# Layer 2 attention: softmax maxima returned in two pieces, a variable lead, causal masks in half-row products

## What was changed

Group order: the pairs of diagonal tiles are (0,2), (3,4), (6,7) in place of (2,3), (4,6), (0,7), so that tiles 0 to 3 are complete after the first groups. For the first and the last set the maxima return in two pieces (query half 0, query half 1), each with its own reduction, transpose and split, and 12 smaller DMAs where a whole set has 6. The constant lead of 1.3 sets becomes a function of the progress of the outputs: 0.45 sets at the start, 1.16 at 0.25, 2.2 at 1 (a lead of 1.2), from there one for one up to output 6, then 7.5 at output 7 and all maxima at 7.2. Each mask of a group, two products over 128 rows, becomes four products over 64 rows.

```diff
--- before.py
+++ after.py
@@ -49,7 +49,6 @@
 NSLOT = 2 * NTOK // P
 NPASS = NSLOT + NE - 1
 NBUF, QBUF, XBUF = 3, 6, 16
-LEAD = 1.3
 NOWHERE = 1 << 20
 ROUND = 1.5 * 2.0 ** 23
 
@@ -1531,7 +1530,7 @@
         max_mm, max_out, mx_step = sem("l2_maxmm"), sem("l2_maxout"), sem("l2_mx")
         sc_mm, exped, masked, pv_mm = sem("l2_scmm"), sem("l2_exp"), sem("l2_masked"), sem("l2_pv")
         oT_copy, oT_tr = sem("l2_oT"), sem("l2_oTtr")
-        CONST, STACKED, MAXROW, SPILLED, MX, MP = 6, 18 * 16, 6 * 16, 6 * 16, 1, 6
+        CONST, STACKED, SPILLED, MX, MP = 6, 18 * 16, 6 * 16, 1, 6
         V0, WO = NT // 2, 0
         PER_S = sum((qc + 1) * TPC for qc in range(CPB))
 
@@ -1555,12 +1554,35 @@
 
 
 
-        GROUPS = [("first", 1), ("all", 2, 1, 0), ("diagonals", 2, 3), ("heads", 3, 1, 0, 384, 0), ("heads", 3, 1, 0, 384, 1),
+        GROUPS = [("first", 1), ("diagonals", 0, 2), ("all", 2, 1, 0), ("heads", 3, 1, 0, 384, 0), ("heads", 3, 1, 0, 384, 1),
+                  ("diagonals", 3, 4),
                   ("heads", 4, 1, 0, 512, 0), ("heads", 4, 1, 0, 512, 1),
                   ("heads", 5, 1, 0, 512, 0), ("heads", 5, 1, 0, 512, 1), ("tail", 5),
-                  ("heads", 6, 1, 0, 512, 0), ("heads", 6, 1, 0, 512, 1), ("all", 6, 2, 512), ("diagonals", 4, 6),
-                  ("heads", 7, 1, 0, 512, 0), ("heads", 7, 1, 0, 512, 1), ("heads", 7, 2, 512, 384, 0), ("heads", 7, 2, 512, 384, 1),
-                  ("diagonals", 0, 7)]
+                  ("heads", 6, 1, 0, 512, 0), ("heads", 6, 1, 0, 512, 1), ("all", 6, 2, 512), ("diagonals", 6, 7),
+                  ("heads", 7, 1, 0, 512, 0), ("heads", 7, 1, 0, 512, 1), ("heads", 7, 2, 512, 384, 0), ("heads", 7, 2, 512, 384, 1)]
+
+
+
+        GROUP_Q0 = 6
+        pieces = lambda s: [0, 1] if s in (0, NSET - 1) else [None]
+        all_rows = [(s, piece) for s in range(NSET) for piece in pieces(s)]
+        row_nr = {row: r for r, row in enumerate(all_rows)}
+        row_tiles = lambda piece: slice(0, TPB) if piece is None else slice(piece * TPC, (piece + 1) * TPC)
+        row_dmas = lambda piece: 6 if piece is None else 6 * SLOTS
+        row_count = lambda piece: HG * TPB if piece is None else HG * TPC
+
+        def rows_landed(s, piece):
+
+            n = sum(row_dmas(p_) for s_, p_ in all_rows[:row_nr[s, piece] + 1] if s_ % NB3 == s % NB3)
+            return max_row[s % NB3], 16 * n
+
+        def lead(at):
+
+            knots = [(0.0, 0.45), (0.25, 1.16), (1.0, 2.2), (NSET - 2.0, NSET - 0.8), (NSET - 1.0, NSET - 0.5), (NSET - 0.8, NSET)]
+            for (a0, m0), (a1, m1) in zip(knots, knots[1:]):
+                if at < a1:
+                    return m0 + (m1 - m0) * (at - a0) / (a1 - a0)
+            return NSET + 1
 
         def order():
 
@@ -1571,9 +1593,11 @@
                 for i, group in enumerate(GROUPS):
                     yield ("max", s, group), s + (i + 1) / len(GROUPS)
                     if s > 0 and i == 1:
-                        yield ("rows", s - 1), s + (i + 1) / len(GROUPS)
+                        yield ("rows", s - 1, pieces(s - 1)[-1]), s + (i + 1) / len(GROUPS)
+                    if len(pieces(s)) > 1 and i == GROUP_Q0 + 1:
+                        yield ("rows", s, 0), s + (i + 1) / len(GROUPS)
                 if s == NSET - 1:
-                    yield ("rows", s), s + 1
+                    yield ("rows", s, pieces(s)[-1]), s + 1
                 yield None, None
 
             def outputs(s):
@@ -1607,7 +1631,7 @@
             at_max, at_out, s_max, s_out = 0.0, 0.0, 0, 0
             gen_max, gen_out = maxima(0), None
             while s_out < NSET:
-                if s_max < NSET and at_max < (at_out if gen_out else s_out) + LEAD:
+                if s_max < NSET and at_max < lead(at_out if gen_out else s_out):
                     step, at = next(gen_max)
                     if at is None:
                         s_max += 1
@@ -1632,6 +1656,10 @@
             yield ("project", NCH - 1)
 
         steps = list(order())
+        for n, step in enumerate(steps):
+            if step[0] == "score":
+                s, qc = step[1], step[2]
+                assert ("rows", s, qc if len(pieces(s)) > 1 else None) in steps[:n]
 
 
         bank_user = []
@@ -1683,9 +1711,13 @@
 
                 def masks(blocks):
 
-                    for half in range(2):
-                        out = ps[:, b0 + half, :].rearrange("p (u n) -> p u n", n=P)[:, 0:HG:blocks, :]
-                        pe.matmul(out, idb[:], tri[:].unsqueeze(1).to_broadcast([P, HG // blocks, P]), start=True, stop=False)
+                    for q64 in range(2):
+                        for half in range(2):
+                            rows = slice(half * HALF, (half + 1) * HALF)
+                            out = ps[:, b0 + half, :].rearrange("p (u n) -> p u n", n=P)[:, 0:HG:blocks, :]
+                            pe.matmul(out, idb[rows, q64, :],
+                                      tri[rows, q64, :].unsqueeze(1).to_broadcast([HALF, HG // blocks, P]),
+                                      start=q64 == 0, stop=False)
 
                 pe.wait_ge(stacked[i], STACKED * (s // NB3 + 1))
                 if n >= 2:
@@ -1719,14 +1751,15 @@
                     maxima(n_max, s, step[2])
                     n_max += 1
                 elif kind == "rows":
-                    pe.wait_ge(mx_step, MP * s + MX)
+                    r, n = row_nr[s, step[2]], row_count(step[2])
+                    pe.wait_ge(mx_step, MP * r + MX)
                     pe.wait_ge(max_out, n_max - 1)
-                    pe.transpose(ps[0:HG * TPB, n_max % 2 * 2, 0:P], mx[:, s % 2, :], ident[:]).then_inc(max_mm, 1)
+                    pe.transpose(ps[0:n, n_max % 2 * 2, 0:P], mx[:, r % 2, 0:n], ident[:]).then_inc(max_mm, 1)
                     n_max += 1
                 elif kind == "score":
                     _, _, qc, kt, h, q0, width = step
                     i = s % NB3
-                    pe.wait_ge(max_row[i], MAXROW * (s // NB3 + 1))
+                    pe.wait_ge(*rows_landed(s, qc if len(pieces(s)) > 1 else None))
                     if n_sc >= 3:
                         pe.wait_ge(*bank_user[n_sc - 3])
                     rows = slice(h % 2 * HALF, h % 2 * HALF + R + 3)
@@ -1858,7 +1891,7 @@
                     dst, src = mxp[:, z, part_, slot::SLOTS, t], ps[:, b0:b0 + 2, 0:width]
                 dv.wait_ge(max_mm, n + 1)
                 if s >= 2:
-                    dv.wait_ge(mx_step, MP * (s - 2) + MX)
+                    dv.wait_ge(mx_step, MP * row_nr[s - 2, pieces(s - 2)[-1]] + MX)
                 dv.tensor_reduce(dst, src, AX_X, ALU.max).then_inc(max_out, 1)
 
             n_max, n_bank = 0, 0
@@ -1873,20 +1906,24 @@
                     n_max += 1
                     max_done[s] = n_max
                 elif kind == "rows":
+                    piece = step[2]
+                    r, n, tiles = row_nr[s, piece], row_count(piece), row_tiles(piece)
+                    rest = mxT[0:n, :]
                     dv.wait_ge(max_out, max_done[s])
-                    dv.tensor_reduce(mx[:, z, :], mxp[:, z].rearrange("p k h t -> p (h t) k"), AX_X, ALU.max).then_inc(mx_step, 1)
+                    dv.tensor_reduce(mx[:, r % 2, 0:n].rearrange("p (h t) -> p h t", h=HG),
+                                     mxp[:, z, :, :, tiles].rearrange("p k h t -> p h t k"), AX_X, ALU.max).then_inc(mx_step, 1)
                     dv.wait_ge(max_mm, n_max + 1)
-                    dv.tensor_scalar(mxT[:], ps[0:HG * TPB, n_max % 2 * 2, 0:P], -1.0, None, ALU.mult).then_inc(max_out, 1)
+                    dv.tensor_scalar(rest, ps[0:n, n_max % 2 * 2, 0:P], -1.0, None, ALU.mult).then_inc(max_out, 1)
                     n_max += 1
                     dv.wait_ge(max_out, n_max)
-                    if s >= 2:
-                        dv.wait_ge(max_row[(s - 2) % NB3], MAXROW * ((s - 2) // NB3 + 1))
+                    if r >= 2:
+                        dv.wait_ge(*rows_landed(*all_rows[r - 2]))
                     for a in range(3):
-                        dv.tensor_copy(mp[:, z, a, :], mxT[:]).then_inc(mx_step, 1)
+                        dv.tensor_copy(mp[0:n, r % 2, a, :], rest).then_inc(mx_step, 1)
                         if a < 2:
-                            dv.wait_ge(mx_step, MP * s + MX + 2 * a + 1)
-                            dv.tensor_tensor(mxT[:], mxT[:], mp[:, z, a, :], ALU.subtract).then_inc(mx_step, 1)
-                            dv.wait_ge(mx_step, MP * s + MX + 2 * a + 2)
+                            dv.wait_ge(mx_step, MP * r + MX + 2 * a + 1)
+                            dv.tensor_tensor(rest, rest, mp[0:n, r % 2, a, :], ALU.subtract).then_inc(mx_step, 1)
+                            dv.wait_ge(mx_step, MP * r + MX + 2 * a + 2)
                 elif kind == "score":
                     n_bank += 1
                 elif kind == "back":
@@ -1991,15 +2028,24 @@
                 if kind == "stack":
                     stack(s)
```

(22 more changed lines are left out.)

## The computation

```python
def _L2_attn_ref(x, w_qkv, w_out):
    ...
    B, S, D = x.shape
    H = N_HEADS
    dh = D // H
    scale = dh ** (-0.5)
    qkv = x @ w_qkv
    q, k, v = jnp.split(qkv, 3, axis=-1)

    def to_heads(t):
        return t.reshape(B, S, H, dh).transpose(0, 2, 1, 3)
    q, k, v = (to_heads(q), to_heads(k), to_heads(v))
    cos, sin = _rope_tables(S, dh, x.dtype)
    q = _apply_rope(q, cos, sin)
    k = _apply_rope(k, cos, sin)
    scores = jnp.einsum('bhqd,bhkd->bhqk', q, k) * scale
    causal = jnp.tril(jnp.ones((S, S), dtype=bool))
    scores = jnp.where(causal, scores, jnp.finfo(scores.dtype).min)
    attn = jax.nn.softmax(scores, axis=-1)
    out = jnp.einsum('bhqk,bhkd->bhqd', attn, v)
    out = out.transpose(0, 2, 1, 3).reshape(B, S, D)
    return out @ w_out

...
h = _layernorm(x, axis=-1) * (1 + ca) + sa
x = x + ga * _L2_attn_ref(h, L2_attn_w_qkv, L2_attn_w_out)
```

## The kernel as it stood

| | |
|---|---|
| time, median of 3 runs | 1294.15 us (1293.76 to 1303.16) |
| the profiled execution | 1292.8 us, its span 1291.4 us |
| mean granted TensorE clock | 0.853 |
| PE busy | 921.1 us (71%) |
| DVE busy | 916.3 us (71%) |
| ACT busy | 567.1 us (44%) |
| POOL busy | 549.0 us (43%) |
| layer 2's maxima and outputs | about 541 to 826 us of the span |

### One profiled run, no edit

The page is one execution under the profiler, slowest core; times in us unless marked ns, Lnnn a source line. Parts: engine busy times, 40 slices in busy tenths (PEclk is TensorE's granted clock), DMA queues, the critical chain, the costliest instruction groups (busy, mean ns, idle before and its releaser), DMA issues.

```text
span 1291.4 us, 18679 instructions
## 1 busy us (share of the span) xinstructions
PE 921.1 (71%) x5207; PEld 536.8 (42%) x5207; DVE 916.3 (71%) x1714; ACT 567.1 (44%) x1212; POOL 549.0 (43%) x553
## 2 busy tenths in 40 slices
PE   6957787888566676568888887759895560468782
PEld 3413233333345543312223322449895340447772
DVE  7689999999899647688888882374443689972223
ACT  3274564566033243317776676424343560123222
POOL 2047896899411223401111111234543687235643
PEclk9958898999778888659999999759998795669896
DMA  8000000000000300511111100151112000011103
GB/s 286 1 0 1 1 1 1 1 0 1 1 0 1 131 1 0 142 28 25 30 27 26 27 3 2 37 208 33 38 32 84 1 1 1 1 45 36 42 32 110
DMA packets 28017, 46.31 MB, mean 36 GB/s; under 512 B 8720, under 2 KB 16408, under 8 KB 26896
## 3 DMA queue, kind: packets, MB, share of 16 engines
q1 hardware_dynamic: 22672, 34.67, 8.6%
q0 software_dynamic: 4096, 8.35, 2.2%
q10 hardware_dynamic: 1152, 2.10, 0.4%
HBM read 34.46 MB, written 12.58 MB: 36 GB/s over the span
## 4 chain that ended last, share of the span: by engine, by line
PE 43%; DVE 29%; issue 11%; ACT 8%; POOL 5%; DMA 3%; SPq 1%; another core or an unknown queue 1%; DVEq 0%; ACTq 0%; POOLq 0%
PE ps L2723 9%; PE ps L1748 6%; PE ps L2732 6%; PE ps L1733 4%; DVE sb_hs L750 3%; POOL sb_gs L889 3%; DVE sb_l_mxp L1862 2%; PE ps L1680 2%; PE ps L588 2%; DVE sb_stats L145 2%; ACT sb_l_rc L2153 2%; DVE sb_xn L168 2%; PE ps L1688 1%; ACT sb_l_pT L1805 1%; DVE ps L710 1%
## 5 line engine op out<-in xcount | busy, mean ns | idle before, releaser
L1862 DVE TENSOR_REDUCE sb_l_mxp<-ps 128x2 f32<-128x1024 f32 (+3 forms) x152 | 171.4, 1164 | 44.4 <-PE ps L1680 43.1
L889 POOL TENSOR_TENSOR sb_gs<-sb_hs,sb_xp 128x512 f32<-128x512 f32 x128 | 161.5, 1281 | 30.6 <-DVE sb_hs L750 28.2
L1805 ACT ACTIVATE sb_l_pT<-ps 128x512 f32<-128x512 f32 (+3 forms) x256 | 111.4, 512 | 83.2 <-PE ps L1733 82.3
L2723 PE MATMUL ps<-sb_hT,sb_f_shared 128*128 x936 | 127.8, 289 | 17.3 <-ACT sb_hT L2754 7.6
L588 PE MATMUL ps<-sb_gs,sb_ident 128*128 128x512 f32 x256 | 135.3, 611 | 1.0 <-POOL sb_gs L889 0.8
L2723 PEld LDWEIGHTS ps<-sb_hT,sb_f_shared 128*128 128x128 f32 x936 | 117.4, 201 | 25.0 <-issue 24.9
L2793 DVE SCALAR_TENSOR_TENSOR sb_f_rows<-ps,sb_f_mask,sb_f_rows 128x128 f32 x78 | 27.4, 351 | 117.9 <-PE ps L2732 66.5
L1733 PE MATMUL ps<-sb_l_qk 51*128 51x512 bf16 (+3 forms) x384 | 92.2, 334 | 24.3 <-ACT sb_l_pT L1805 12.0
L2821 POOL DMA_INDIRECT moe_y<-sb_f_rows,sb_f_rowi x64 | 64.4, 1006 | 83.2 <-DVE sb_f_rows L2793 70.2
L849 ACT ACTIVATE sb_xp<-ps 128x512 f32<-128x512 f32 x96 | 57.2, 596 | 87.3 <-POOL sb_gs L889 45.4
L2732 PE MATMUL ps<-sb_sw_f_out,sb_f_hid 128*128 x624 | 88.1, 286 | 9.4 <-issue 5.3
(11 more groups left out here) (396 smaller groups left out, 2054.0 us busy)
## 6 DMA issues: line engine op xcount, KB each, us to landing
sb_sw_f_in<-w_f_in SPq DMA_DIRECT2D x2, 2048.0 KB, 10.3
sb_sw_f_out<-w_f_out SPq DMA_DIRECT2D x2, 2048.0 KB, 12.3
sb_l_qk<-spill SPq DMA_DIRECT2D x112, 32.0 KB
spill<-sb_l_parts SPq DMA_DIRECT2D x12, 256.0 KB, 3.9
moe_y<-c_f_zero SPq DMA_DIRECT2D x1, 2048.0 KB, 9.8
sb_sw_f_up<-w_f_up SPq DMA_DIRECT2D x1, 2048.0 KB, 13.0
moe_h<-sb_f_rows SPq DMA_DIRECT2D x8, 256.0 KB, 5.1
sb_f_rows<-moe_y SPq DMA_DIRECT2D x8, 256.0 KB, 6.1
```

The lines of the kernel that those rows point to most:

```text
L889: gp.tensor_tensor(gs[:, q % SL, :], hs[:, q % SL, :], cs[:, k % 2, hf * CH:(hf + 1) * CH], ALU.mult).then_inc(times_c, 1)
L1805: ac.activation(pT[e % 3][:, h, 0:width], ps[:, 4 + n_bank % 3, 0:width], ACT.Exp, scale=L2_SCALE).then_inc(exped, 1)
L1862: dv.tensor_reduce(dst, src, AX_X, ALU.max).then_inc(max_out, 1)
L2723: m = pe.matmul(ps[:, 2 * (i % 2) + n, fs], own[:, i % 2, n, fs], xr[:, bass.ds(r, 1), :], start=True, stop=True)
```

## Forecast, written ahead of the run

VectorE's maxima were taken to set the pace before 573.9 us, then outputs, with waits for rows not free. Start, middle, end and masks summed to +15 to +36 us; +21 was taken, giving 1315 us, range 1297 to 1330.

## Measured

The edit cost 4.2% of the run time.

The changed kernel took 1352.11 us (median of 10 runs, 1347.41 to 1355.46) against 1297.84 us for the kernel before (10 runs, 1290.73 to 1303.16): ratio 1.0417, 95% interval 1.0389 to 1.0446. That is 54 us slower, where 21 us had been predicted and 1330 us was the upper end of the range.

A forecast was written before the change was run, and what follows sets the result against it.

The forecast's parts named there:

- the start: Set 0 in two pieces: first scores 12 to 15 us earlier, second piece near 580 to 587; sum 0 to +5 us.
- the end: Last set: half its maxima fall into 6 us of outputs, few scores hide the second piece's chain; +6 to +12 us.
- the middle: Sets 1 to 6: rows requested some 4 us later with no slack, about 3 us of stall each; +12 to +20 us.
- The direction: Whole kernel: slower, chance 0.62, against 0.31 for within 1% and 0.07 for faster by over 1%.
- cheap catching up: After the start: maxima beside outputs are nearly free (30.9 us a set, 28.5 without), so catching up costs about 3 us.
- The masks: Masks of the groups: four half-row products, two at a time, stream the same columns; 1 to 3 us saved in all.
- The rival: Whole change: small transfers land fast, outputs hide the request, most of the earlier start survives; 1286 us, faster by over 1% 0.07.

## Afterwards

### Why the prediction was right in direction and wrong in size

The main cause of the 54 us: TensorE issues maxima and outputs in one order, and the change asks for the rows (a set's maxima, sent by DMA into its query operand) so late that the first score of every set stands before rows that have not landed. TensorE's matmuls waited 45.0 us for those landings, against 2.2 us before, and behind the waits its granted clock fell to half or little more (0.50 to 0.59 in stretches of 10.5 us). With the lead and the pieces undone, and masks and group order kept, the kernel took 1288.29 us. The parts, each from a pair of runs: the start (set 0 in two pieces, lead 0.45 rising to 1.16) 22 us, 1310.34 with it as the only change of lead and pieces against 1288.29 without it; the end (last set in two pieces, its lead lowered) 11 us, 1321.70 with start and end against 1310.34; the middle (lead 1.2 for 1.3) 30 us, 1352.11 against 1321.70 with the middle's lead at 1.3 again; masks and order -7 us, 1288.29 against 1294.96 for the old kernel. They add up to 56 us; by the ratios, which each go by the old kernel's time in the same series, they are 22, 11, 29 and -8 us, 54 in all.

- **The direction held, and so did the wait as its cause.** The prediction read that before the change the rows landed 0.41 us after TensorE was ready, so a tenth of a set less lead had no slack to eat. The old kernel with nothing changed but its lead, 1.2 for 1.3, went from 1294.96 to 1318.27 us.
- **A step that failed: a wait was priced as its own length.** For the middle the prediction took 3 us of stall for each of sets 1 to 6 and nothing for what follows, 12 to 20 us in all; by the runs it was 30. The six waits were 4.33, 3.65, 4.12, 2.71, 3.03 and 3.62 us, 21.5 in all, but from the first score of set 2 to that of set 6 each set took 5 to 6 us more. Behind the waits of sets 2 and 3 the granted clock was 0.50 and 0.55 over 10.5 us, at or near the level of 1.2 GHz, with TensorE busy for 10.4 and 10.3 us of it. With 15 useless products put into each wait of sets 2 to 6 the clock was 1.00 in the 10.5 us behind the waits of sets 2 to 5, and the way from set 2's first score to set 6's took 138.4 instead of 147.9 us (125.6 before the change), though the rows landed no sooner (at sets 2 and 3 the score came 7.2 and 7.7 us after their reduction in both kernels, at sets 4 and 5 later with the products): of the 22.4 us lost there, 9.6 came back with the clock. The kernel's ratio fell from 1.0417 to 1.0344. The Trainium skill, "TensorE: Matmul & The Clock Gate", section "What's actually happening", says that the throttled state is the default and that activity releases it; the traces agree at these four waits, where the clock fell without the products and was 1.00 behind them; behind the fifth, at set 6, it was 0.67 with them and 0.52 without.
- **The larger miss: the start was mis-sized.** It was put at 0 to 5 us, of which about 3 for catching up with the maxima, and the runs show 22. That the first score would come 12 to 15 us sooner, near 560 us, was right (12.5, at 561.39). That the second piece would be there by 587 us, where the second half of set 0 had begun before anyway, was nearly right: this half began at 589.50 instead of 583.83 us. What was missed came behind it: this half took 29.9 us to the first score of set 1 where it had taken 21.6, with a clock of 0.84 instead of 1.00, maxima still to catch up, and another wait of 4.33 us for set 1. At the first score of set 1 the changed kernel was 14.0 us behind the old one; in the traces of the runs with and without the start (otherwise alike) it was 17 us, and their times differ by 22. The 12.5 us of earlier scores bought only the outputs of the first half, run at a clock of 0.50 from 561.4 to 584 us. How the 22 us split between clock, waits and catching up was not measured. The premise of cheap catching up was that a set takes 28.5 us without maxima and 30.9 with them; but the stretch read for the 28.5 (773.88 to 802.35) still had maxima beside it for its first 7 us, until 781.
- **The end was about right.** Between the first and the second half of set 7 the trace shows 14.7 us lost, the runs 11; 6 to 12 had been given. The second piece's 12 transfers were requested with too few scores left, and TensorE waited 5.05 us. One reading behind this term was off: before the change the last rows had not long landed; their last transfer was issued by 787.18 us, 3.5 us ahead of the score at 790.66.
- **The masks gained**, 2.6 us in the trace over six sets, within the 1 to 3 us allowed; the timed gain of the masks alone was 8.6 us (1291.25 against 1299.85), more than that and not located. The Trainium skill, "TensorEngine Tiling (Array Packing)", section "Key Properties", says that changing the tiling mode drains TensorE while changing only the tile does not; the trace fits, as the way from mask to diagonal product fell from 0.54 to 0.43 us when the masks became half-row products like the diagonal ones, though no run changes the mode alone.
- **The rival** that small transfers land fast, outputs hide the request and the kernel gets faster did not come: 12 issues took 7.49 us where 6 took 3.73, and from the reduction of a first piece to its score it was 10.9 us (550.46 to 561.39), at the upper end of the 7 to 11 given.

### What to carry to other kernels

Where one engine issues the producer's and the consumer's work in one order, a lead is only as large as the slack that it leaves at the consumer's wait: read that wait in the trace first (here 0.41 us) before taking any lead away, and count what stands behind the blocked instruction as blocked too. Price a wait of TensorE as its length plus what the following stretch costs at the lower granted clock; here four sets lost 22.4 us, with waits of 13.5 us in them, and 9.6 of the 22.4 came back when the clock was held up. Here an earlier first result bought nothing, as the next piece of the same operand came later than before.

### What the hardware showed that was not expected

- In the changed kernel each wait of 2.7 to 4.1 us at sets 2 to 6 was followed by 10.5 us at a mean granted clock of 0.50 to 0.59 with TensorE busy for 9.7 to 10.4 us of it; in the old kernel with a lead of 1.2, a wait of only 1.17 us at set 4, which closed a stretch of 3.9 us with TensorE busy for 1.82 of it, was followed by 10.5 us at 0.67. With 15 products of 512 columns in each wait (3.41 us of work at four of them, 5.78 at set 5) the stretch behind was at 1.00 for four of the five, and the kernel got faster by added work (ratio 1.0344 instead of 1.0417).
- The issue of a transfer on SyncE's queue took 0.62 us whether it carried 16 rows of 128 elements (6 in 3.73 us) or 4 (12 in 7.49 us), so each of the two pieces took twice the issue time of a whole set's rows. From the last issue to the score it was another 1.1 to 1.2 us in both.
